# A decoder layer on one core: unchanged results late, more places for the experts, scatters one expert behind, chunks of the maxima by a table

## The edit

Four things are changed. The layer norm of the unchanged tokens of batches 0 to 6 is made in the last 19 slots and stored with one DMA; that of batch 7 stays behind its routing. Its arrays lie in buffers that are free by then (`bias_raw`, `qe`). The experts have places for the weights of four, for the rows of all eight, and for the results of three; the first four experts' weights are loaded while the last attention runs. GpSimd makes the deviation of expert e before it scatters expert e - 1. A slot holds 0 to 3 chunks of the maxima, by a table of estimated costs of each job on TensorE and VectorE; a head group's 26 chunks stay in the same 13 slots.

```diff
-        at(f0 + 14, "stat3", b)
-        at(f0 + 14, "dev3", b)
-        at(f0 + 15, "norm3", b)
-        at(f0 + 16, "prestore", b)
-    at(SLOTS * (B - 1) + TT + 1, "wload", B - 1)
+    for b in range(B - 1):
+        at(STEPS - 19 + b, "stat3", b)
+        at(STEPS - 11 + b, "norm3", b)
+    at(STEPS - 12, "dev3", 0)
+    at(STEPS - 3, "prestore", 0)
+    at(STEPS + 14, "stat3", B - 1)
+    at(STEPS + 14, "dev3", 1)
+    at(STEPS + 15, "norm3", B - 1)
+    at(SLOTS * (B - 1) + 2 * TT + 1, "wload", B - 1)
...
+    CHUNK = (0.31, 1.0)
+    SHARES = {"qe": (0.32, 0.0), "sc": (0.32, 1.25), "pt": (0.62, 0.0), "pv": (0.65, 0.0), "ctxT": (0.62, 0.0),
...
+    for q in range(B * NQ):
+        window = range(TT * q - LEAD, TT * (q + 1) - LEAD)
+        te_all = sum(shares(j)[0] for j in window) + UQ * CHUNK[0]
+        ve_all = sum(shares(j)[1] for j in window) + UQ * CHUNK[1]
+        ratio = ve_all / te_all
+        given, te, ve = 0, 0.0, 0.0
+        for i, j in enumerate(window):
+            te += shares(j)[0]
+            ve += shares(j)[1]
+            want = int((ratio * te - ve) / (CHUNK[1] - ratio * CHUNK[0]) - given + 0.5)
+            count = max(0, min(3, want, UQ - given), UQ - given - 3 * (TT - 1 - i))
+            first_unit[j] = (n, n + count)
...
-        w1s = later(2, FF)
-        w2s = later(2, FT * D).rearrange("p i (f d) -> p i f d", f=FT)
-        NE = 4
-        ein = later(NE, NR, DW)
+        NW, NRES = 4, 3
+        w1s = later(NW, FF)
+        w2s = later(NW, FT * D).rearrange("p i (f d) -> p i f d", f=FT)
...
-        res = later(2, NR, D)
+        res = later(NRES, NR, D)
...
+        ein = bias_raw[:, 0:E * NR * DW].rearrange("p (e r d) -> p e r d", e=E, r=NR)
...
+        unch = qe[:].rearrange("p t h s -> p (t h s)").rearrange("p (n d) -> p n d", n=NTOK)
...
         def units(j):
-            n = 2 * (j + LEAD)
-            return (n, n + 1) if 0 <= n < 2 * STEPS else (None, None)
+            n0, n1 = first_unit.get(j, (0, 0))
+            return [n0 + i if n0 + i < n1 else None for i in range(3)]
...
             sp.wait_ge(s_sct, 16 * NTOK)
-            for e in range(NE):
+            wait_kept(sp, "sc", B - 1, H - 1)
+            for e in range(2):
                 load_rows(e)
+            store_unchanged(B - 1, B)
             for e in range(2, E):
-                sp.wait_ge(s_eow, e - 1)
-                load_weights(e % 2, e)
-                if e + NE - 2 < E:
-                    sp.wait_ge(s_eo, e - 1)
-                    sp.wait_ge(s_es[e % 2], 16 * NR * (e // 2))
-                    load_rows(e + NE - 2)
+                load_rows(e)
+            for e in range(NW, E):
+                sp.wait_ge(s_eow, e - NW + 1)
+                load_weights(e % NW, e)
...
             for e in range(E):
                 pool.wait_ge(s_mv4, e + 1)
                 deviation(mv4[:, e % 2, :, 1], rs4[:, e % 2], s_rs4)
-                pool.wait_ge(s_res, e + 1)
-                for r in range(NR):
...
+                if e:
+                    scatter(e - 1)
+            scatter(E - 1)
...
                 if name == "xo":
                     bank, done = wait_full(dve, name, b, arg)
-                    wait_past(dve, s_pre, 16 * b)
...
             for j in range(J0, J1):
                 one, two = in_two(j)
-                a, c = units(j)
+                a, c, d = units(j)
                 n, m = halves(j)
                 unit(a)
                 scores(n)
...
                 unit(c)
                 scores(m)
                 for each in two:
                     job(*each)
+                unit(d)
```

More of the change, by code:

```diff
@@ L128, in decoder_layer, with shares @@
         at(f0 + 13, "disp", b)
-        at(f0 + 14, "stat3", b)
-        at(f0 + 14, "dev3", b)
-        at(f0 + 15, "norm3", b)
-        at(f0 + 16, "prestore", b)
-    at(SLOTS * (B - 1) + TT + 1, "wload", B - 1)
-    J0, J1 = min(plan), max(plan) + 1
+    for b in range(B - 1):
[7 more added lines that the diff above has]
+    at(SLOTS * (B - 1) + 2 * TT + 1, "wload", B - 1)
+    J0, J1 = min(plan), max(plan) + 1
+    CHUNK = (0.31, 1.0)
+    SHARES = {"qe": (0.32, 0.0), "sc": (0.32, 1.25), "pt": (0.62, 0.0), "pv": (0.65, 0.0), "ctxT": (0.62, 0.0),
[4 rows of a table added]
+              "cum": (0.15, 1.2), "place": (0.0, 1.4), "mT": (0.16, 0.4)}
+    SCORES, PRODUCT, TURN = 0.62, 0.62, 0.3
+    def shares(j):
+        te = sum(SHARES.get(job[0], (0.0, 0.0))[0] for job in plan.get(j, ()))
+        ve = sum(SHARES.get(job[0], (0.0, 0.0))[1] for job in plan.get(j, ()))
+        if 0 <= j + 1 < STEPS:
+            te += SCORES
+        if 0 <= j < STEPS and j % TT % 2:
+            te += 2 * PRODUCT + TURN
+        if 0 <= j < STEPS and j % TT == TT - 1 and TT % 2:
+            te += PRODUCT + TURN
+        return te, ve
+    first_unit = {}
+    n = 0
+    for q in range(B * NQ):
[10 more added lines that the diff above has]
+            first_unit[j] = (n, n + count)
+            given += count
+            n += count
+        assert given == UQ
     SIDE = ("xT", "qk", "v", "ctxT", "kp", "vp", "qe", "sc", "pt", "pv", "so", "soT", "wp", "x1T", "cq",
@@ L279, in decoder_layer @@
         rs4 = later(2, NR)
-        st3 = sb("st3", [P, ST, 6])
-        mv3 = sb("mv3", [P, ST, 2])
-        rs3 = sb("rs3", [P, ST])
+        ein = bias_raw[:, 0:E * NR * DW].rearrange("p (e r d) -> p e r d", e=E, r=NR)
+        un0 = E * NR * DW
+        st3 = bias_raw[:, un0:un0 + 6 * NTOK].rearrange("p (n k) -> p n k", n=NTOK)
+        mv3 = bias_raw[:, un0 + 6 * NTOK:un0 + 8 * NTOK].rearrange("p (n k) -> p n k", n=NTOK)
+        rs3 = bias_raw[:, un0 + 8 * NTOK:un0 + 9 * NTOK]
+        unch = qe[:].rearrange("p t h s -> p (t h s)").rearrange("p (n d) -> p n d", n=NTOK)
         banks = [ctx.enter_context(nc.psum_tensor(f"bank{i}", [P, 512], f32)) for i in range(8)]
@@ L344, in decoder_layer @@
         s_sct = sem("tokens_dispatched")
-        s_ew = [sem("expert_weights_loaded_0"), sem("expert_weights_loaded_1")]
-        s_ei = [sem(f"expert_rows_loaded_{i}") for i in range(NE)]
+        s_ew = [sem(f"expert_weights_loaded_{i}") for i in range(NW)]
+        s_ei = [sem(f"expert_rows_loaded_{e}") for e in range(E)]
         s_et = sem("expert_rows_transposed")
@@ L358, in decoder_layer @@
         s_pre = sem("unchanged_results_stored")
-        s_es = [sem(f"expert_results_stored_{i}") for i in range(2)]
+        s_es = [sem(f"expert_results_stored_{i}") for i in range(NRES)]
         def wait_full(eng, name, b, arg=0):
@@ L473, in load_rows, with store_unchanged @@
                     n = min(P, CAP - r * P)
-                    sp.dma_start(ein[0:n, e % NE, r, :], d_disp[e * CAP + r * P:e * CAP + r * P + n, :]
-                                 ).then_inc(s_ei[e % NE], 16)
+                    sp.dma_start(ein[0:n, e, r, :], d_disp[e * CAP + r * P:e * CAP + r * P + n, :]
+                                 ).then_inc(s_ei[e], 16)
+            def store_unchanged(b0, b1):
+                sp.wait_ge(s_un, b1)
+                sp.dma_start(out[b0:b1].rearrange("b (t p) d -> p (b t) d", p=P),
+                             unch[:, b0 * ST:b1 * ST, :]).then_inc(s_pre, 16)
             def job(name, b, arg):
@@ L553, in job @@
                 if name == "prestore":
-                    sp.wait_ge(s_un, b + 1)
-                    sp.dma_start(out[b].rearrange("(t p) d -> p t d", p=P), y2[:]).then_inc(s_pre, 16)
+                    store_unchanged(0, B - 1)
                 if name == "wload":
-                    sp.wait_ge(s_pv, TT * (NQ * (B - 1) + 1))
-                    for e in range(2):
+                    sp.wait_ge(s_pv, TT * (NQ * (B - 1) + 2))
+                    for e in range(NW):
                         load_weights(e, e)
@@ L570, in _ @@
             sp.wait_ge(s_sct, 16 * NTOK)
-            for e in range(NE):
+            wait_kept(sp, "sc", B - 1, H - 1)
+            for e in range(2):
                 load_rows(e)
+            store_unchanged(B - 1, B)
             for e in range(2, E):
-                sp.wait_ge(s_eow, e - 1)
-                load_weights(e % 2, e)
-                if e + NE - 2 < E:
-                    sp.wait_ge(s_eo, e - 1)
-                    sp.wait_ge(s_es[e % 2], 16 * NR * (e // 2))
-                    load_rows(e + NE - 2)
-            sp.wait_ge(s_pre, 16 * B)
-            for i in range(2):
-                sp.wait_ge(s_es[i], 16 * NR * (E // 2))
+                load_rows(e)
+            for e in range(NW, E):
+                sp.wait_ge(s_eow, e - NW + 1)
+                load_weights(e % NW, e)
+            sp.wait_ge(s_pre, 16 * 2)
+            for i in range(NRES):
+                sp.wait_ge(s_es[i], 16 * NR * len(range(i, E, NRES)))
         @block.gpsimd
@@ L653, in job @@
                 if name == "dev3":
-                    pool.wait_ge(s_mv3, b + 1)
-                    deviation(mv3[:, :, 1], rs3[:], s_rs3, EPS / 4)
+                    n0, n1 = ((B - 1) * ST, NTOK) if b else (0, (B - 1) * ST)
```

(51 more changed lines are left out.)

## The program it belongs to

```python
x = layernorm(x + self_attention(x))            # x: 8 x 256 x 128, 16 heads of 8
x = layernorm(x + cross_attention(x, ctx))      # ctx: 8 x 1601 x 128, 16 heads of 8
t = x.reshape(-1, 128)
probs = softmax(t @ Wr); idx = argmax(probs); pmax = max(probs)
pos = place of the token among those of its expert; kept = pos < 320
eout = relu(rows_of_expert @ W1) @ W2           # 8 experts, 128 -> 512 -> 128
out = where(kept, eout[token] * pmax, t)
x = layernorm(x + out)
```

## The kernel as it stood

| what | value |
|---|---|
| time, median of 3 runs | 1112.55 us (1111.39 to 1116.8) |
| the profiled execution: its time, its span | 1111.06 us, 1109.2 us |
| busy over the span: PE, DVE, ACT, POOL | 945.7, 734.5, 691.7, 398.5 us |
| busy in the 120 us from 440 to 560: PE, DVE, ACT, POOL | 113.47, 90.84, 89.96, 50.36 us |
| granted TensorE clock, 200 to 1000 us | 1.00 of full speed |
| granted TensorE clock, 1020 to 1040 and 1060 to 1080 us | 0.53 and 0.85 |
| reduction of a chunk of the maxima (L849) | 768 times, 685 ns each |
| last product of the attention, first transposition of an expert's rows | end near 1012 us, start 1033.61 us |

### One profiled run, no edit

One profiled execution on the slowest core, in us unless ns is written; L12 is line 12 of the kernel. 1 busy time (PEld: TensorE's weight loads), 2 busy tenths in 40 slices (PEclk: granted clock), 3 DMA queues, 4 the chain that ended last, 5 costly groups with the idle time before them and its releaser, 6 DMA issues.

```text
span 1109.2 us, 23777 instructions
## 1 busy us (share of the span) xinstructions
PE 945.7 (85%) x8540; PEld 535.1 (48%) x8674; DVE 734.5 (66%) x1932; ACT 691.7 (62%) x1371; POOL 398.5 (36%) x563
## 2 busy tenths in 40 slices
PE   2466569999999999999999999999999899895674
PEld 1134336555645564556455655565556444342553
DVE  5023487778777777777777777777777877842333
ACT  1234337777777777777777777767776677674110
POOL 5445533432354235423542255235423300200245
PEclk9579799999999999999999999999999999997787
DMA  6484772665156514761476147613751112100241
GB/s 193 122 260 157 232 248 68 184 199 177 48 170 217 181 51 154 223 190 51 138 221 208 51 130 229 197 64 101 213 173 50 51 50 76 49 1 1 57 115 35
DMA packets 129847, 148.02 MB, mean 133 GB/s; under 512 B 13250, under 2 KB 115243, under 8 KB 127427
## 3 DMA queue, kind: packets, MB, share of 16 engines
q1 hardware_dynamic: 123651, 141.06, 40.7%
q10 hardware_dynamic: 4800, 3.42, 1.0%
q0 software_dynamic: 1280, 2.01, 0.5%
HBM read 91.28 MB, written 55.00 MB: 132 GB/s over the span
## 4 chain that ended last, share of the span: by engine, by line
PE 54%; DVE 20%; issue 6%; ACT 5%; POOL 5%; DMA 4%; SPq 3%; another core or an unknown queue 2%; ACTq 1%; POOLq 0%; DVEq 0%
PE bank L1035 49%; DVE mx L849 12%; PE bank L1091 5%; DVE zp L896 3%; ACT pr L715 2%; DMA d_rel<-qe 2%; POOL d_disp L662 1%; SPq L463 1%; DMA bias_raw<-d_rel 1%; POOL out_dram L679 1%; ACT pT L756 1%; DMA ks_raw<-in_L_ffn_W_dram 1%; ACT k L706 1%; POOL rest L387 1%
## 5 line engine op out<-in xcount | busy, mean ns | idle before, releaser
L849 DVE TENSOR_REDUCE mx<-bank 128x1 f32<-128x512 f32 x768 | 503.0, 685 | 165.0 <-PE bank L1035 106.1
L715 ACT ACTIVATE pr<-bank 128x512 f32<-128x512 f32 x832 | 479.3, 601 | 193.7 <-PE bank L1035 180.5
L1035 PE MATMUL bank<-qs,ks_raw 128*128 128x256 bf16 x1664 | 314.5, 273 | 18.6 <-issue 10.5
L1035 PE MATMUL bank<-ks_raw,qs 128*128 128x512 bf16 (+1 forms) x890 | 262.9, 331 | 29.4 <-DVE mx L849 24.3
L636 POOL TENSOR_TENSOR zp<-zp,smx 128x512 f32<-128x512 f32 x128 | 132.8, 1038 | 298.9 <-DVE smx L896 298.9
L1035 PE MATMUL bank<-pr,vb 128*9 128x256 f32 x3328 | 221.6, 380 | 0.1
L1035 PEld LDWEIGHTS bank<-qs,ks_raw 128*128 128x128 bf16 x1664 | 157.1, 98 | 106.0 <-ACT pr L715 9.6
L1035 PEld LDWEIGHTS bank<-ks_raw,qs 128*128 128x128 bf16 x1024 | 86.7, 97 | 190.7 <-DVE mx L849 119.0
L896 DVE CUSTOM_DVE_ANT_0 zp<-bank,bias_raw 128x256 f32<-128x256 f32 x256 | 97.5, 418 | 68.9 <-DMA bias_raw<-d_rel 35.8
L1035 PEld LDWEIGHTS bank<-pr,vb 128*9 128x9 f32 x3328 | 68.9, 89 | 89.7 <-issue 43.5
L756 ACT ACTIVATE pT<-bank 128x512 f32<-128x512 f32 x128 | 76.5, 598 | 28.0 <-PE bank L1091 28.0
(11 more groups left out here) (178 smaller groups left out, 900.2 us busy)
## 6 DMA issues: line engine op xcount, KB each, us to landing
d_rel<-qe SPq DMA_DIRECT2D x128, 256.0 KB, 3.2
bias_raw<-d_rel SPq DMA_DIRECT2D x64, 512.0 KB, 4.6
ks_raw<-d_k SPq DMA_DIRECT2D x96, 300.8 KB
d_k<-kp SPq DMA_DIRECT2D x24, 401.0 KB, 5.5
ctxs<-in_ctx_dram SPq DMA_DIRECT2D x8, 768.0 KB, 5.4
sq<-d_sq SPq DMA_DIRECT2D x32, 144.0 KB
sk<-d_sk SPq DMA_DIRECT2D x96, 48.0 KB
qs<-d_q SPq DMA_DIRECT2D x32, 144.0 KB
```

The lines of the kernel that those rows point to most:

```text
L715: nc.scalar.activation(pr[:, n % NPR, :], b_sc[n % 3][:, :], ACT.Exp, scale=SCALE).then_inc(s_ex, 1)
L849: nc.vector.tensor_reduce(mx4[:, h, st, c % NFC:c % NFC + 1], bank[:, 0:CH], AX, ALU.max).then_inc(s_mr, 1)
L1035: return nc.tensor.matmul(dst, lhsT, rhs, start=start, stop=stop, skip_group_check=shared)
```

## On the chip

Faster: a run takes 2.5% less time than it did.

The changed kernel took 1085.49 us (median, 1084.96 to 1086.91) beside 1112.09 us of the kernel before: a ratio of 0.9754, 95% interval 0.9725 to 0.9783. The profiled execution took 1085.02 us. The first two lines of its page: the span, then the busy time of each engine with its share of the span and its instructions.

The account below looks back on a forecast made before the run. TensorE's in-order queue was taken to set the attention's pace and the experts the end; 1112.5 less 6 (experts), 9 (norms) and 5 (table) gave about 1092 us, 80% range 1072 to 1106.

Parts of the forecast that it names:

- Experts: Expert stage at the kernel's end: waits and slow matmuls gone, less the later scatter's cost, about 6 us faster.
- The two waits for weights: TensorE idle for expert weights, 2.94 and 3.44 us: both go, 6.4 us, about 8.6 with 2.2 of slow matmuls.
- the later scatter: Expert 6's scatter now behind the last deviation: costs about 4.3 us, less 1.8 for the VectorE round trip it hides.
- Norms: Seven unchanged results leave the attention: if half of their wait and work reaches TensorE, 9 us go.
- Table: Chunks of the maxima in the attention placed by estimated costs: 5 us taken, because the costs are rough.
- the quarter: Share of the table's possible gain in the attention taken as forecast: 5 of some 20 us.
- the ceiling: Most the table can win: TensorE's waits at the maxima, 9.8 us in 360, some 20 us over the attention.
- The rival: Three chunks in one slot share two banks in the attention, TensorE waits longer, 27 us more; slower given 0.06.
- The end near 1125 us: Kernel time given for the case of 27 us more waiting for banks, even with the experts' gain.

## Review

### Why the prediction came out as it did

The direction and the range held: 1092 us (1072 to 1106) was said, 1085.5 us came, 26.6 us below the kernel before instead of 20. The measured gain has three causes of like size, told apart by putting one back or doing one alone: about 9 us from the experts' stage and the step into it, about 8 us from the layer norms of unchanged tokens that left the attention, and about 9 us net from the table of chunks. With two chunks in every slot again the kernel took 1094.5 us, so the table is worth 9.0 us and the rest 17.0; of the rest, the traces put 8.9 us behind the attention's end (7.5 in the experts, 1.4 before them), which leaves 8.1 us for the norms (7.3 us at the attention's end, read from the two traces).

**Experts: 6 us said, 7.5 us came.** The two waits for weights and the slow matmuls behind them were put at 8.6 us; TensorE's way through the eight experts became 8.5 us shorter, and the experts follow each other every 6.02 us from the second on. That 8.5 is so near is in part luck: from the second expert's second layer on 9.2 us were won, and 0.7 us were lost ahead of it (13.2 us instead of 12.5). There TensorE, which had stood idle for 9 us, ran longer at the lower of its two clocks: the granted clock was 0.50 of full speed in the first 6 us, beside 0.59 in the kernel before, where it had stood idle for 10. The scatter that now stands behind the last norm was put at 4.3 us, less 1.8 us for a round trip to VectorE that it hides, 2.5 us in all; 1.0 us came. The step at fault is that the later scatter was counted as a pure cost at the end, as if GpSimd had been free for the last norm before. It was not: it began the last expert's deviation at 1097.70 us, as soon as it was through with the scatter ahead of it, 3.2 us behind TensorE's last matmul; now it begins it 2.05 us behind that (1069.22 us).

```profile
1097.70 0.27 POOL L617 TENSOR_SCALAR ks_raw<-ks_raw 128x3 f32<-128x3 f32 x1
```

```profile
1069.22 0.23 POOL L672 TENSOR_SCALAR ks_raw<-ks_raw 128x3 f32<-128x3 f32 x1 [1.02 <-DVE ks_raw L894]
```

These 1.2 us pay for half of the 2.2 us by which the way from there to the end of the last scatter grew (6.6 to 8.8 us). With the scatters put back to their old place and all else as changed, GpSimd took 6.65 us for an expert while TensorE took 6.02, fell behind, and the stage took 70.0 us instead of 68.1. So once no expert waits for weights, GpSimd is the next limit, and scattering one expert behind is what keeps it off.

**The step into the experts: not foreseen, 1.4 us.** The load of the first experts' rows stood behind the store of the last unchanged result, in the same queue. Now it stands ahead of it: the dispatch's last indirect DMA ended at 1028.35 us and the first load was issued at 1030.53, 2.2 us later; after, it is 1010.68 and 1011.91 us, 1.2 us.

**Norms: 9 us said, about 8 us came.** The mechanism was right. Half of 1.35 us of work and 1.2 us of waiting was to reach TensorE in each of seven batches, 1.3 us; with two chunks in every slot a batch became 1.5 us shorter, all in the one head group of four in which the norm had stood (27.42 to 25.93 us), and the other three kept their time within 0.02 us. With the table the same step is worth 1.0 us (27.57 to 26.55 us). The sum came out near by some luck: seven times 1.5 would be 10.5 us, but the last two of the seven gained only 0.5 us each, and the first outputs came 1.4 us later, for a reason that was not looked for. The place to which the norms went cost nothing: the last two head groups took 17.58 and 15.02 us with the norms and without.

**Table: 5 us said, 9.0 us net came, and this is the term that was mis-sized.** The waits view had 9.8 us in 360 for TensorE's wait for a free bank, some 20 us over the attention; that was taken as the most that a table can win, and a quarter of it as the forecast, because the table's costs are rough. The step that failed is the quarter. The period of a batch fell by 1.51 us, from 111.35 to 109.84 us, and by 2.0 us in the kernel before with the table alone, which took 11.8 us less: half to two thirds of the 3.1 us a batch that the ceiling amounts to. Rough costs did little harm: with VectorE's left out altogether the kernel was as fast.

The ceiling itself was not passed, but it was read from too low a figure. A matmul's modelled end covers part of a stop. Estimated from distances between starts, TensorE stood about 20 us ahead of chunks in four batches with two in every slot, where the view's line for matmuls has 6.6 us, and 14 us with the table: of the 6.0 us by which these batches became faster, some 5 are such stops. The view also has a line for the weight loads ahead of the chunks, which is too high, since a weight load waits while matmuls still run; for the kernel before, in the same 360 us,

```profile
PEld bank L1035 <- DVE mx L849: 40.6, 100, 1.4
```

The Trainium skill, Perfetto Trace Analysis, section Identifying the Most-Contended Engine, says that matmul busy time is a poor measure of how close a kernel is to its limit, because pipelined matmuls look smaller in the trace. This trace agrees that it is a poor measure, but here the rows look larger: four transpositions are drawn 0.60 us long and release the next after 0.43 us, so a stop of 0.41 us is drawn as 0.24.

At the start the table does harm. Used from the fourth head group on, it left the first outputs at 196.5 us instead of 200.2, and the kernel took 1081.8 us; the steady part is the same, so 3 to 4 us of the table's gain are lost in its first three groups (3.2 us beside the first outputs of the kernel with two chunks in every slot, 197.0 us). That the loss lies in these groups is shown; which of their loads or jobs takes it was not tried.

**What in the table does it.** The prediction said no more than that the table saves TensorE's waits for VectorE at the maxima. The reading closest at hand, that it keeps chunks out of slots in which VectorE is busy with other jobs, doesn't hold. With VectorE's costs struck from the table the period was 109.97 us and the time 1083.4 us, as good. With TensorE's costs struck, so that chunks only avoided VectorE's busy slots, the period was 114.36 us and the time 1114.0 us, slower than the kernel before. So of the tables tried it is the counts that follow TensorE's work that win. Why they do is argued and not shown. The durations fit: TensorE passes a chunk in about 0.22 us, VectorE reduces it in 0.69, and there are two banks, so that in a slot that is short on TensorE two chunks can come too soon. But the waits do not tell the tables apart. VectorE stood idle ahead of its reductions for 90.7 us in four batches with two in every slot and for 71.4 us with the table, yet for 90.9 us with the table without VectorE's costs, which is as fast, and for 91.0 us with the one without TensorE's, which is slowest. TensorE's own stops could not be summed for these two, whose traces lack matmul records. The place within a slot has a share: two chunks at the middle and end of every slot gave a period of 110.78 us, 0.57 of the 1.51 us. How the two add up, and how much comes from moving chunks between head groups (28, 25, 23 and 28 in a batch's four instead of 26 each), was not taken apart further.

**The rival.** That three chunks in one slot share two banks and cost TensorE some 27 us was named as the way to slower. With a table that follows TensorE's work it did not come. With the one that ignores it, a loss of that size did: 3.0 us a batch over two in every slot, with the same limit of three, where the 27 us come to 3.4; that it was lost to waits for the banks is likely and was not shown. The risk lay not in the number three, but in the slots that get them. The end near 1125 us that was given for this case takes off the norms' 9 us as well as the experts' 6; with the experts' gain alone, as it was worded, it would have been 1133.5.

### What to carry to other kernels

Where one engine makes pieces fast and another takes them slowly through two buffers, try placing the pieces by the maker's time; the taker's other jobs mattered less here. Estimate a stop of TensorE from the distances between the starts of its rows, against the usual distance for the same shape: the idle time of the matmuls' rows is too low for it, that of the weight loads too high. And when a stage's first limit goes, work out each engine's time for one turn of its loop: here 6.02 us on TensorE left GpSimd's 6.65 us as the next limit, and taking a round trip out of GpSimd's loop was worth 2.0 us.

### What the runs showed of the hardware

An indirect DMA of up to 128 rows of 128 floats occupies GpSimd for 0.9 to 1.15 us, with 0.30 us from one to the next. Where its data had just come from VectorE, 1.77 us passed first, 0.86 us of which was VectorE's own work; with the data long there, 0.20 to 0.30 us. The span went on for 4.9 us behind the end of the last one, before (1104.32 to 1109.2) and after (1078.01 to 1082.9). The Trainium skill, Perfetto Trace Analysis, section DMA Instruction — SWDGE (GPSIMD), says that such a row ends when the descriptors are made and not when the data has moved, and the trace agrees in that the program doesn't end with the row; what fills the 4.9 us it doesn't show.

The pace of the attention repeats to 0.01 us: two kernels that differ only behind the attention or ahead of its fourth group (scatters at once; table from the fourth group on) had the changed kernel's period of 109.84 us, and the same times by group within 0.02 us. Differences of a tenth of a per cent are to be seen in one trace there, where times of whole runs spread over 1 to 5 us. The start repeats less well: two kernels that are the same up to there gave their first outputs at 196.49 and 197.03 us.
